# Eight-core network kernel: first quantisation job put ahead, two of sixteen placings moved between engines in four jobs, ternary sums formed in PSUM, head groups projected as they are mixed

**Profiler page.** One profiled execution on the slowest core, in us unless ns is written; L12 is line 12 of the kernel. 1 busy time (PEld: TensorE's weight loads), 2 busy tenths in 40 slices (PEclk: granted clock), 3 DMA queues, 4 the chain that ended last, 5 costly groups with the idle time before them and its releaser, 6 DMA issues.

```text
span 847.0 us, 8479 instructions; the slowest of 8 cores (843.1 to 847.0 us)
## 1 busy us (share of the span) xinstructions
PE 664.9 (78%) x2947; PEld 310.0 (37%) x2947; DVE 693.5 (82%) x925; ACT 619.0 (73%) x614; POOL 18.8 (2%) x37
## 2 busy tenths in 40 slices
PE   2997657898867666998999998866897596967678
PEld 0333214433312223433444443334344462534333
DVE  4599999889999899999879778987899889963332
ACT  2899999999878989989989999966476335300100
POOL 5300000000000000000000000000000000000000
PEclk9999999999988998999999999985898657998599
DMA  6941000442501130153446454256789512655054
GB/s 213 318 150 62 0 1 1 130 162 84 179 42 58 34 100 0 38 171 99 140 160 184 143 163 164 75 198 199 199 253 278 194 53 74 150 174 152 6 173 151
DMA packets 41322, 108.53 MB, mean 128 GB/s; under 512 B 12048, under 2 KB 21056, under 8 KB 35520
## 3 DMA queue, kind: packets, MB, share of 16 engines
q1 hardware_dynamic: 16560, 77.58, 29.4%
q10 hardware_dynamic: 24720, 30.41, 11.6%
HBM read 96.28 MB, written 11.70 MB: 127 GB/s over the span
## 4 chain that ended last, share of the span: by engine, by line
DVE 42%; PE 32%; ACT 16%; issue 8%; DMA 1%; SPq 0%; ACTq 0%; DVEq 0%
DVE errs L1471 13%; ACT w_err L1452 9%; PE bank L1059 5%; PE half L1427 4%; PE half L1434 4%; PE bank L536 4%; ACT w_int L1399 4%; PE bank L1185 4%; PE bank L911 3%; PE half L1059 2%; DVE compact L740 2%; PE half L1424 1%; DVE w_nat L1519 1%; DVE w_int L1514 1%; PE bank L843 1%
## 5 line engine op out<-in xcount | busy, mean ns | idle before, releaser
L1471 DVE TENSOR_REDUCE errs<-w_err 128x32 f32<-128x2048 f32 x128 | 287.9, 2279 | 44.5 <-ACT w_err L1452 44.0
L1452 ACT ACTIVATE w_err<-half 128x1024 f32<-128x1024 f32 x256 | 254.7, 1071 | 22.4 <-PE half L1434 15.8
L1399 ACT ACTIVATE w_int<-w_ratio 128x2048 uint8<-128x2048 f32 x128 | 250.9, 1961 | 1.0 <-DVE w_ratio L1363 1.0
L1427 PE MATMUL half<-w_int,w_err 128*128 128x512 fp8e4 x480 | 149.2, 394 | 64.1 <-ACT w_err L1452 63.9
L1434 PE MATMUL half<-w_int,w_err 128*128 128x512 fp8e4 x512 | 157.0, 389 | 0.0
L1427 PEld LDWEIGHTS half<-w_int,w_err 128*128 128x128 bf16 x480 | 36.8, 99 | 159.7 <-ACT w_err L1452 132.2
L1434 PEld LDWEIGHTS half<-w_int,w_err 128*128 128x128 bf16 x512 | 51.3, 100 | 69.4 <-issue 15.4
L536 PE MATMUL bank<-slab,xT 128*80 128x512 f32 (+4 forms) x152 | 64.9, 567 | 4.6 <-DVE rows L599 3.0
L1059 PE MATMUL bank<-slab,xT 128*80 128x352 f32 (+1 forms) x184 | 65.7, 495 | 1.3 <-ACT xT L494 1.0
L911 PE MATMUL bank<-slab,oT 128*80 128x512 f32 x104 | 53.0, 643 | 1.5 <-ACT oT L850 1.5
L1185 PE MATMUL bank<-slab,hidT 128*80 128x512 f32 (+1 forms) x104 | 49.0, 593 | 0.0
(11 more groups left out here) (237 smaller groups left out, 880.7 us busy)
## 6 DMA issues: line engine op xcount, KB each, us to landing
w_nat<-in_n_L_gu ACTq DMA_DIRECT2D x8, 1024.0 KB, 7.7
slab<-in_moe_d SPq DMA_DIRECT2D x8, 768.0 KB, 4.4
slab<-in_moe_g SPq DMA_DIRECT2D x8, 704.0 KB, 4.1
slab<-in_moe_u SPq DMA_DIRECT2D x8, 704.0 KB, 4.2
slab<-in_L_wo SPq DMA_DIRECT2D x5, 1024.0 KB, 6.9
slab<-in_L0a_wq SPq DMA_DIRECT2D x4, 1024.0 KB, 14.9
slab<-in_L0a_wo SPq DMA_DIRECT2D x4, 1024.0 KB, 4.7
L_pr_store<-w_nat ACTq DMA_DIRECT2D x4, 1024.0 KB, 5.4
```

What stands on the lines that cost most here:

```text
L1399: e.activation(c.r, c.job.v, ACT.Relu, bias=QMAX, scale=-1.0 / c.n).then_inc(q_placed.sem, 1)
L1427: e.matmul(bank, minus, c.before.r[:, part].bitcast(F8), start=False, stop=True, skip_group_check=True)
L1452: e.activation(c.d[:, half * HALF:(half + 1) * HALF], halves[half][:, :], ACT.Square, bias=-QMAX * c.n).then_inc(q_sq.sem, 1)
L1471: e.tensor_reduce(c.job.errs[:, c.k, :], by_group(c.d), AX, ALU.add).then_inc(q_read.sem, 1)
```

**Timings so far.**

| | us |
|---|---|
| median of 3 runs | 849.43 |
| lowest and highest | 848.07, 851.4 |
| the profiled execution, its time | 848.84 |
| its span (slowest core; the others 843.1 to 846.5) | 847.0 |
| PE busy | 664.9 (78%) |
| DVE (VectorE) busy | 693.5 (82%) |
| ACT (ScalarE) busy | 619.0 (73%) |
| DMA queue, bytes | 108.53 MB, mean 128 GB/s |

**Reference program.**

```python
def mse_quant_dequant(w):                      # L1 feed-forward: int5, groups of 64
    amax = max(abs(wb)); base = max(amax, 1e-8) / 15
    for s in SHRINKS:                          # 16 values, 0.4 to 1.0
        scale = base * s
        deq = clip(round(wb / scale), -15, 15) * scale
        err = sum((deq - wb) ** 2)
        # keep the scale with the least err
    return clip(round(wb / best_scale), -15, 15) * best_scale

def ternary_quant(w, g=64):                    # L2 feed-forward, bf16
    scale = clip(mean(abs(w_g)), 1e-8, None)
    w_hat = clip(round(w_g / scale), -1, 1) * scale
    return w + stop_gradient(w_hat - w)        # formed as (w_hat - w) + w in bf16

h = tok(x)
h = h + attn_L0(ln(h)); h = h + ffn_L0(ln(h))  # the second holds attention and 8 experts
h = h + attn_L1(ln(h)); h = h + int5_mlp(ln(h))
h = h + attn_L2(ln(h)); h = h + ternary_mlp(ln(h))
h = h + attn_L3(ln(h)); h = h + mlp_L3(ln(h))
```

**Modification.**

- The first int5 job is loaded in two halves with a semaphore each; its magnitudes and group maxima are taken half by half, and VectorE, ScalarE and TensorE no longer begin by waiting for the constants and patches together. ScalarE does a tiny operation first. The identity is the first small load. The new order lists run more of job 0 before the embedding.
- In int5 jobs 4 to 7, candidates 5 and 11 are placed by VectorE (`min(v / n, 15)` to a byte) instead of ScalarE (`relu(15 - v / n)`): 8 of 128 placings. The signs of the step matrices and the bias of the square follow.
- A ternary job no longer adds `more + w` on VectorE; TensorE adds them in PSUM while it transposes, with two matmuls by the identity for each 128 columns, in four parts of 512 columns of float32 instead of two of 1024 of bfloat16. The mean magnitudes are folded 16 times instead of 4 on TensorE, so VectorE reduces 128 columns instead of 512, and two small operations replace three.
- In every attention layer the projection of a head group (four chunks of 128) is emitted once that group is mixed, not after all groups.
- From the L3 attention on, six more slab places are made of tiles that the quantisation no longer needs.
- New order lists for the three engines.

```diff
@@
...
 SLAB = 2048
-RING = 5
+RING, LATE_PLACES = 5, 6
 GROUP = 64
@@
 ORDER = {
     "pe": [
...
+DVE_JOBS, DVE_PLACES = range(4, 8), (5, 11)
...
+FOLDS = 16
@@
...
         turn_bank = banks[2]
-        score_rings = {name: Ring(banks[3:5] if name in ("L2", "L3") else banks[0:2]) for name in ATTN}
+        score_rings = {name: Ring(banks[4:6] if name in ("L2", "L3") else banks[0:2]) for name in ATTN}
         mix_bank = banks[2]
@@
...
         slab_list, other_loads = [], []
+        slab_places = Ring([Buffer(s[:, :]) for s in slabs])
+        for place, sem in zip(slab_places.buffers, slab_in):
+            place.sem = sem
         class Slab:
             def __init__(self, src, after=None):
-                n = len(slab_list)
-                self.src, self.after = src, after
-                whole = slabs[n % RING][:, :]
+                place = slab_places.next()
+                self.src, self.after = src, list(after or ())
+                self.before, place.pending = place.pending, self
+                if not self.before and place.free:
+                    self.after.append(place.free)
+                whole = place.ap
                 self.ap = (whole if src.dtype == F32 else whole.bitcast(src.dtype))[:, 0:src.shape[1]]
-                self.arrived = slab_in[n % RING].mark(16)
+                self.arrived = place.sem.mark(16)
                 self.read = None
@@
...
-        def attend(items, kr, vr):
-            sc, sm, tu, n = {}, {}, {}, len(items)
-            for i in range(n + 3):
+        def attend(items, kr, vr, wo, dst):
+            sc, sm, tu, mixes, n = {}, {}, {}, {}, len(items)
+            for i in range(n + 4):
+                if i >= 4 and (i == n + 3 or items[i - 3][3] != items[i - 4][3]):
+                    at = items[i - 4][3]
+                    pr = emit(Project(Slab(ins[wo][:, at * D:(at + 4) * D]), at, i == n + 3, mixes[i - 4].copied, dst))
                 if i < n:
@@
...
                     emit(tu[i - 2])
-                if i >= 3:
+                if 3 <= i < n + 3:
                     name, hs, ms, o, part, q, qr = items[i - 3]
-                    m = Mix(name, tu[i - 3], ms, o, part, vr)
-                    steps.append(m)
+                    mixes[i - 3] = Mix(name, tu[i - 3], ms, o, part, vr)
+                    steps.append(mixes[i - 3])
                 if i < n:
                     steps.append(Exp(sc[i]))
-                if i >= 3:
-                    steps.append(Late(m))
-            return m.copied
+                if 3 <= i < n + 3:
+                    steps.append(Late(mixes[i - 3]))
+            return pr.summed
         class Project(Step):
@@
...
-        def project(name, nchunks, ready, dst):
-            slabs_ = [Slab(ins[name][:, c * D:(c + 4) * D]) for c in range(0, nchunks, 4)]
-            for i, slab in enumerate(slabs_):
-                step = emit(Project(slab, 4 * i, slab is slabs_[-1], ready, dst))
-            return step.summed
@@
...
             items = [i for g in range(groups) for i in attention_items(name, g, qT[g], qr[g])]
-            return project(name + "_wo", 4 * groups, attend(items, kr, vr), dst)
+            return attend(items, kr, vr, name + "_wo", dst)
         class Combine(Step):
@@
...
                 assert n < len(nat_bufs) or self.load_free
-                self.in_sem = nat_in[at].sem
+                self.in_sem, self.half_in = nat_in[at].sem, None
                 self.arrived = nat_in[at].mark(16)
@@
...
                     self.store = stores[matrix].rearrange("p (c n) -> p c n", n=D)[:, :, j * P:(j + 1) * P]
+                if n == 0:
+                    self.half_in = first_half_in.mark(16)
                 self.slab_at = (0, 2, 5)[n] if n < 3 else None
@@
...
                     e.wait_ge(*self.load_free)
+                if self.half_in:
+                    e.dma_start(self.w[:, 0:HALF], self.load[:, 0:HALF]).then_inc(self.half_in[0], 16)
+                    e.dma_start(self.w[:, HALF:], self.load[:, HALF:]).then_inc(self.in_sem, 16)
+                    return
                 e.dma_start(self.w.rearrange("p (c i) -> p c i", i=D) if self.up else self.w, self.load
@@
...
             def dve(self, e):
+                amax, base, rbase = (self.job.stat[:, i, :] for i in range(3))
+                at = 0
+                if self.job.half_in:
+                    at = HALF
+                    e.wait_ge(*self.job.half_in)
+                    e.tensor_reduce(amax[:, 0:at // GROUP], by_group(self.job.w[:, 0:at]), AX, ALU.max, apply_absolute_value=True
+                                    ).then_inc(in_order.sem, 1)
+                    in_order.mark()
                 e.wait_ge(*self.job.arrived)
-                amax, base, rbase = (self.job.stat[:, i, :] for i in range(3))
-                e.tensor_reduce(amax, by_group(self.job.w), AX, ALU.max, apply_absolute_value=True).then_inc(in_order.sem, 1)
+                e.tensor_reduce(amax[:, at // GROUP:], by_group(self.job.w[:, at:]), AX, ALU.max, apply_absolute_value=True
+                                ).then_inc(in_order.sem, 1)
                 e.wait_ge(*in_order.mark())
@@
...
             def act(self, e):
-                e.wait_ge(*self.job.arrived)
+                at = 0
                 if self.free:
                     e.wait_ge(*self.free)
-                e.activation(self.job.v, self.job.w, ACT.Abs).then_inc(q_abs.sem, 1)
+                if self.job.half_in:
+                    at = HALF
+                    e.wait_ge(*self.job.half_in)
+                    e.activation(self.job.v[:, 0:at], self.job.w[:, 0:at], ACT.Abs)
+                e.wait_ge(*self.job.arrived)
+                e.activation(self.job.v[:, at:], self.job.w[:, at:], ACT.Abs).then_inc(q_abs.sem, 1)
         class Scaled(Step):
@@
...
+                self.by_dve = job.number in DVE_JOBS and k in DVE_PLACES
+                self.lacks = 0.0 if self.by_dve else QMAX
         class Place(Step):
...
                 c.r_buf, c.r, self.free = b, b.ap, b.free
-                c.placed = q_placed.mark()
+                c.placed = (q_placed_dve if c.by_dve else q_placed).mark()
...
                 c = self.c
+                if c.by_dve:
+                    return
                 e.wait_ge(*c.job.scaled)
...
+            def dve(self, e):
+                c = self.c
+                if not c.by_dve:
+                    return
+                e.wait_ge(*c.job.scaled)
+                if self.free:
+                    e.wait_ge(*self.free)
+                e.tensor_scalar(c.r, c.job.v, 1.0 / c.n, QMAX, ALU.mult, ALU.min).then_inc(q_placed_dve.sem, 1)
         class Differ(Step):
@@
...
                 c = self.c
-                plus, (_, minus) = by_step[c.k][0], by_step[c.k - 1]
+                add = by_step[c.k][1 if c.by_dve else 0]
+                take = by_step[c.k - 1][0 if c.before and c.before.by_dve else 1]
                 for half, read in zip(range(2), self.read):
@@
...
                         for bank, part in zip(banks_, parts):
-                            e.matmul(bank, minus, c.before.r[:, part].bitcast(F8), start=False, stop=True,
+                            e.matmul(bank, take, c.before.r[:, part].bitcast(F8), start=False, stop=True,
                                      skip_group_check=True)
...
                     for bank, part in zip(banks_, parts):
-                        i = e.matmul(bank, plus, c.r[:, part].bitcast(F8), start=False, stop=True,
+                        i = e.matmul(bank, add, c.r[:, part].bitcast(F8), start=False, stop=True,
                                      skip_group_check=c.k > 0)
@@
...
                     e.wait_ge(*c.differed[half])
-                    e.activation(c.d[:, half * HALF:(half + 1) * HALF], halves[half][:, :], ACT.Square, bias=-QMAX * c.n
+                    e.activation(c.d[:, half * HALF:(half + 1) * HALF], halves[half][:, :], ACT.Square, bias=-c.lacks * c.n
                                  ).then_inc(q_sq.sem, 1)
         class Sum(Step):
@@
         class TurnWeights(Step):
...
-            def __init__(self, job, part, parts, src, dst, dt, idn):
-                self.job, self.part, self.parts, self.src, self.dst, self.idn = job, part, parts, src, dst, idn
+            def __init__(self, job, part):
+                self.job = job
                 self.bank, self.bank_free = take_bank(turned_banks, self)
-                self.view = self.bank.ap if dt == F32 else self.bank.ap.bitcast(dt)
-                self.width = JOBW // parts
+                self.cols = slice(part * JOBW // 4, (part + 1) * JOBW // 4)
                 self.turned, self.copied = q_turned.mark(), q_copied.mark()
...
                 self.stored = None
-                if part == parts - 1 and job.kept:
+                if part == 3 and job.kept:
                     job.turned = self.copied
-                elif part == parts - 1:
+                elif part == 3:
```

(91 more changed lines are left out.)

**Estimate beforehand.** The prediction took quantisation to set the pace for about the first 600 us, int5 jobs nearly filling ScalarE, then ternary jobs VectorE. Terms of -5, -5, -10 and -5 us sum to -25, from 849.4 to about 825 us, range 811 to 841.

**Outcome.** New time over old: 0.9835, so faster.

| | before | after |
|---|---|---|
| median, us | 848.83 (4 runs) | 835.3 (4 runs, 834.03 to 836.22) |
| ratio, 95% interval | | 0.9835 (0.9823 to 0.9847) |
| profiled execution: span, us | 847.0 | 832.9 |

The account below looks back on a forecast made before the run.

Parts of the forecast that it names:

- ternary term: Ternary jobs: 12 additions (14.6 us) and 6 to 8 us of smaller operations leave VectorE; half counted, -10 us.
- Placings term: Int5 jobs: moved placings take 15.7 us off ScalarE, add at most 18 us to VectorE; a third counted, -5 us.
- Start term: Kernel start: halves and job 0 ahead of the embedding bring the first placing near 13 us, 6 us earlier; -5 us.
- Projection term: L2 and L3 attention: half the projection matmuls, some 8 to 12 of 0.64 us, leave their layer's end; -5 us.
- The forecast's way to slower: TensorE's added matmuls and single turning bank, and VectorE's placings, delay the chain; new order stalls: 856 us; slower 0.04.

**Why the prediction was right on the direction and too large.**

The forecast was 825 us, the sum of four gains: 5 us for an earlier start, 5 for two of sixteen placings moved from ScalarE to VectorE in four jobs, 10 for the ternary jobs, and 5 for projecting head groups in L2 and L3 as they are mixed. The measured time was 835.3 us against 848.8: faster, inside the range, with a gain of 13.5 us instead of 24. Every worth below was measured by undoing one part in the kernel after, in its new order (for the start, with the old order up to the first placings).

**The main cause of the gain is engine work taken off the two engines that the quantisation fills, most of all off VectorE in the ternary stage.** Between the end of the int5 weights and the L3 norm VectorE was busy for 154.0 us before and 126.4 after, and the stage went from 180.0 to 167.5 us. With the ternary addition, the wider reduction and the extra small operation put back on VectorE, all in the same order, that stage took 176.8 us: 9.3 of its 12.5 us are gone. That kernel took 847.5 us, but this closeness to the time of before is partly chance, as the ternary term below says. That layer work was carried ahead of the stage doesn't explain its gain: the old work in the new order had it carried ahead too, and its ternary stage took 184.2 to 185.0 us. VectorE's ratio of busy time to elapsed time up to the L3 norm is the same before and after, 659.9 of 756.0 us and 646.1 of 739.3 (87% both).

**Ternary term (10 us forecast): close in its stage, smaller in the kernel.** The forecast's 20.6 to 22.6 us of VectorE work were 22.2, and taking them away gave 9.3 us in that stage. That only part is converted fits with TensorE now leading: it is busy 139.4 of the 167.5 us, VectorE 126.4, and ScalarE's copies out of the one turning bank wait for it for 36.2 us (28.0 before). With the work put back TensorE's granted clock in the stage was 0.82 instead of 0.89, and the matmuls of the layers in it kept TensorE busy for 4.6 us more, so up to half of the 9.3 us may come through the clock; no run separates the two. The kernel with the work put back was 12 us slower in its median, but about 5 of them lie in the last stage, which took 46.8 us instead of 41.7 on its four slowest cores, at a granted clock of 0.81 where the kernel after has 1.00. The ternary work doesn't explain that. Its four other cores span 834.2 to 840.2 us against 829.4 to 832.9: about 7 us.

**Placings term (5 us): right in mechanism and size.** With all placings on ScalarE the kernel took 841.3 us, 6 us more. The cost on VectorE, bounded at 18 us in the forecast by a reduction of the same 2048 elements, was 8 x 1.22 = 9.7 us. The Trainium skill, in "VectorE: DVE Perf Modes", section "Mode 2×_2P — use both read ports for one tensor", says that a float32 operation with one tensor source in SBUF delivers two results per cycle while one with two tensors stays at one. This trace agrees: the placing takes 1216 ns and the two-tensor scaling 2290 ns for the same 2048 elements.

**Start term (5 us): right in size, by a different route.** With the old start the kernel took 839.5 us, 4 us more. The forecast had the first placing near 13 us, 6 us earlier; it came at 15.05, 4.1 us earlier. It is the order that gave it, scaling job 0 ahead of the embedding (12.72 us instead of 17.67); loading in two halves brought the maxima only 0.5 us ahead of that run, and not ahead of the kernel before (11.84 us against 11.55).

**Projection term (5 us): in L3 wrong, and of the wrong sign; in L2 not isolated.** The step that failed took the matmuls of the first group to leave the end of the layer. (Its count was low as well: half of the projection matmuls of L2 and L3 are 16 and not 8 to 12.) In L3 they leave it only to stand ahead of the second group's mix, which is just as much on the path: mix, projection, mix, projection instead of mix, mix, projection. Nothing waits there that they could fill. With only the L3 projections put back to the end the kernel took 832.2 us, 3 us less than after, of which its trace shows 2.1 us in L3 on most cores and 0.4 on two. 0.5 us is seen directly in the L3 attention, 51.4 us against 51.9: sixteen matmuls took 9.9 us in two pieces and 8.6 in one, and the mix between them gives back 0.8.

TensorE comes to these sixteen from the softmax, whose stretch has a granted clock of 0.53 in after. The first eight have a median of 1057 ns, the last eight 592 ns, the granted clock of their stretches being 0.58 and 1.00; the two levels are 1.2 and 2.4 GHz. Behind the next norm, the feed-forward begins at a granted clock of 0.50 and then 0.65, where before it was 0.63 and 0.77. It takes 41.7 us instead of 40.2, with the same matmuls.

The Trainium skill states in "TensorE: Matmul & The Clock Gate", section "Part 1: The HAM clock gate (the "warmup" mystery)", that the engine's default is the low clock and activity releases it; the trace agrees in that the clock rises within a block of matmuls and is down again behind a norm.

In the kernels profiled here with early L3 projections every core's feed-forward took 41.4 us or more. With late ones it took 40.0 to 40.2 us on 22 cores of 32, 40.9 to 41.0 on eight (the old work in the new order) and 41.7 to 41.8 on two, which belong to the kernel that differs from after in nothing else. So the link from the split to the clock is likely, not fixed, and how the split leads to it is open. Of the 2.7 us by which L3 grew, the split thus accounts for 0.5 and probably 1.5; the rest comes with a lower clock in the L3 attention, 0.70 instead of 0.73, which stayed at 0.70 with the projections late.

**What the sum left out.** The forecast put the new order at nothing beyond the earlier start. The three terms that held, 4, 6 and 9 us, less the 3 of L3, make 16 us and not 13.5; with the 7 us that the ternary term is worth to the kernel they make 14, which may be chance, since the new order and the projections of L0 to L2 are not in the sum. The int5 stage alone shortened by 4.3 us where start and placings would give 10. These values are taken inside order lists that fit the new work. The old work in the new order took 880.7 us, 32 us more than in its own; so a part undone in the new order can be charged more than it is worth against the old kernel, and the terms don't have to add up. Part of the int5 stage's missing 6 us may be work moved rather than lost: 4 us more of VectorE's layer work now lies in it (519.75 less 505.94 us of busy time, less the 9.7 of the placings). The forecast's way to slower, a stall by the new order at 856 us, did not come about with the new work; with the old work it did.

**Open.** What projecting by group is worth in L0, L1 and L2 was not isolated. With all projections last and the other steps in the new order the kernel took 853.6 us, but ScalarE then waited for TensorE for 34.0 us in the int5 stage against 15.8 in the kernel before, whose lists interleave the same late projections; that looks like misfit of order. Its ternary stage was 3.5 us longer, which can be misfit too or the worth of projecting early in L2. Whether the new work would gain in the old order was not tried. The extra slab places were not tried alone; the chain of waits has 2% of DMA after and 1% before.

**What to carry to other kernels.**

Moving an operation earlier gains only if the engine would have waited at that place: ask what the next instruction there waits for, and whether it is on the path itself. Work taken off a full engine paid at about half here, where a second engine was nearly as full: 7.9 us for 15.1 off ScalarE with the placings, 9.3 us for 22.2 off VectorE with the ternary sums. Where the issue order is fixed by a list that was fitted to one set of instructions, undoing a part inside it can overstate the part's worth, and the list has to be tried with the old work too. A median of the slowest core can hide a lower clock on some cores: compare the stages core by core before an undone part is given its price.

**What the runs showed of the hardware.**

The same 104 matmuls of the L3 feed-forward took 40.2 us at a mean granted clock of 0.93, 41.7 at 0.91 and 46.8 at 0.76; with the L3 projections late they took 40.0 to 40.2 at 0.96, so the mean alone does not give the time. The 46.8 us appeared on four cores of a kernel that differs only in stages that had ended 50 us before, and there the granted clock was neither of the two levels but 0.81 for 37.5 us. One of eight cores of the same execution can differ from the others in its clock: in the kernel after, the L3 attention took 50.6 us on core 4 at 0.73, and 51.9 on the other seven at 0.70. A term of 2 us at the end of a kernel is not read from one core alone.
